# Depthwise-tap placement in the attention stage and the stage order of the MLP, in a fused four-layer fp32 image kernel

### What is the reference?

```python
# attention: q = elu(x @ Wq + b) + 1; k likewise; rope on both
z   = 1.0 / (einsum('bnhd,bhd->bnh', qh, kmean) + 1e-06)
out = einsum('bnhd,bhde->bnhe', qr, kv) * z[..., None]
ta  = out + dwconv3x3(v, lepe_w, lepe_b)                 # "lepe"
t   = shortcut + ta * act_res @ outproj_w + outproj_b
# MLP
t   = t + dwconv3x3(t, cpe2_w, cpe2_b)                   # "cpe2"
tn2 = layernorm(t, n2_g, n2_b)                           # over channels
t   = t + gelu(tn2 @ fc1_w + fc1_b) @ fc2_w + fc2_b      # 128 -> 512 -> 128
# the layer after: a binary 3x3 convolution of sign(t)
```

### What was edited?

Three things change.

- lepe, in the attention stage: the taps left and right of the centre (`bank_tap`) are added by VectorE into the PSUM pair that holds numerator and convolution, after the convolution, and no longer into the SBUF tile of the centre tap ahead of it. The lags of the stage are larger by one, and the lists are reordered.
- cpe2, in the MLP stage: taps 1 and 2 were multiplied by ScalarE into tiles of their own and added to the chain by GpSimd. Now VectorE does them in the chain like taps 3 to 8, with one accumulator tile for each parity of the block.
- The lists of the MLP stage are reordered, and lags of the norm, the up products, the down products and the sign are shorter by one for most of their parts. The next image's layers start at step 15 in place of 16.

```diff
-TERM_TAPS = (1, 2)
-VECTOR_TAPS = (3, 4, 5, 6)
-CHAIN = 1 + len(TERM_TAPS) + len(VECTOR_TAPS)
+VECTOR_TAPS = (1, 2, 3, 4, 5, 6)
+CHAIN = 1 + len(VECTOR_TAPS)
...
-        def chain_tile(conv, n, p):
-
-            return region_tile(0, 2 * n + p)
+        def chain_tile(p):
+
+            return region_tile(0, p)
...
-                def add_term(conv, n):
-                    def stage(b, p):
-                        g.wait_ge(term_done[n], termed(i, b))
-                        g.wait_ge(tap_done[n - 1], tapped(i, b))
-                        g.tensor_tensor(chain_tile(conv, n, p), chain_tile(conv, n - 1, p), chain_tile(conv, n, p),
-                                        ALU.add).then_inc(tap_done[n], 1)
-                    return stage
...
-                pipelined(g, NB, [(3, ta), (1, turned)])
-
-                taps = [add_term("cpe2", tap) for tap in TERM_TAPS]
-                pipelined(g, NB, [(0, tap) for tap in taps])
+                pipelined(g, NB, [(2, turned), (3, ta)])
...
-                def term(conv, n, k, used):
-
-
-                    def stage(b, p):
-                        if n == TERM_TAPS[-1]:
-                            a.wait_ge(used, done(i, b - 2))
-                        else:
-                            a.wait_ge(tap_done[n + 1], tapped(i, b - 2))
-                        a.activation(by_row(chain_tile(conv, n, p)), prow(k, b, *TAPS[n]), ACT.Copy,
-                                     scale=tap_weight(conv, TAPS[n])).then_inc(term_done[n], 1)
-                    return stage
+                def first_tap(b, p):
+
+                    a.wait_ge(g_t, done(i, b - 2))
+                    a.wait_ge(f2_t2, done(i, following(b)))
+                    a.activation(by_row(chain_tile(p)), prow(1, b), ACT.Identity, scale=tap_weight("cpe2", TAPS[0]),
+                                 bias=col("cpe2_b")).then_inc(tap_done[0], 1)
...
-                pipelined(a, NB, [(0, query_exp), (1, reciprocal), (1, lepe_centre)])
+                pipelined(a, NB, [(3, lepe_centre), (0, query_exp), (1, reciprocal)])
...
-                tap, first, second = terms("cpe2", 1, 0, f2_t2, g_t)
-                mlp = [(4, gelu(0)), tap, (6, sign), (4, gelu(1)), first, second, (4, gelu(2)), (3, g_root),
-                       (4, gelu(3)), (2, g_squares)]
+                mlp = [(5, sign), (3, gelu(0)), (0, first_tap), (3, gelu(1)), (2, g_squares), (3, gelu(2)),
+                       (2, g_root), (3, gelu(3))]
...
-                pipelined(pe, NB, [(0, query), (1, denominator), (2, attend), (3, project), (2, convolve)])
+                pipelined(pe, NB, [(3, attend), (3, convolve), (4, project), (0, query), (1, denominator)])
...
-                mlp = [(4, up(0)), (5, down(3)), (4, up(1)), (4, down(0)), (4, up(2)), (4, down(1)),
-                       (3, g_variance), (4, up(3)), (4, down(2)), (2, g_centre)]
+                mlp = [(3, up(0)), (4, down(3)), (3, up(1)), (2, g_centre), (3, up(2)), (2, g_variance),
+                       (3, down(0)), (3, up(3)), (3, down(1)), (3, down(2))]
...
+                def bank_tap(n):
+
+                    def stage(b, p):
+                        if n == 1:
+                            v.wait_ge(f2_conv, done(i, b))
+                        else:
+                            v.wait_ge(side_taps, sided(i, "lepe", b, 1))
+                        v.scalar_tensor_tensor(out=rows_of(pair(4)),
+                                               in0=prow(0, b, *TAPS[n]).rearrange("p (a r) w -> p a r w", a=2),
+                                               scalar=tap_weight("lepe", TAPS[n]), in1=rows_of(pair(4)),
+                                               op0=ALU.mult, op1=ALU.add).then_inc(side_taps, 1)
+                    return stage
+
                 def add_taps(b, p):
                     v.wait_ge(side_taps, sided(i, "lepe", b, 2))
-                    v.wait_ge(f2_conv, done(i, b))
+                    v.wait_ge(f2_centre, done(i, b))
                     v.wait_ge(f2_out, done(i, b - 2))
                     v.tensor_tensor(halves(tile(2 + p)), halves(tile(4 + p)), pair(4), ALU.add).then_inc(f2_lepe, 1)
...
-                left = side_tap("lepe", 0, 4, 1, f2_centre)
-                right = side_tap("lepe", 0, 4, 2, f2_centre)
-                pipelined(v, NB, [(2, left), (2, right), (0, query_phi), (1, weigh), (3, residual2), (2, add_taps)])
+                pipelined(v, NB, [(1, query_phi), (2, weigh), (3, bank_tap(1)), (3, bank_tap(2)), (3, add_taps),
+                                  (4, residual2)])
...
-                taps = [chain_tap(v, i, "cpe2", tap, 1, lambda p: chain_tile("cpe2", 2, p)) for tap in VECTOR_TAPS]
-                mlp = [(1, taps[0]), (1, taps[1]), (5, x3), (1, taps[2]), (1, taps[3]), (1, tap_7), (1, tap_8),
-                       (3, g_normalise)]
+                taps = [(1, chain_tap(v, i, "cpe2", tap, 1, chain_tile)) for tap in VECTOR_TAPS]
+                mlp = [(4, x3)] + taps + [(2, g_normalise), (1, tap_7), (1, tap_8)]
...
-                middle(i, [(16, begin(i + 1, True)), (16 + NB, conv_run(i + 1))])
+                middle(i, [(15, begin(i + 1, True)), (15 + NB, conv_run(i + 1))])
```

More of the change, by code:

```diff
@@ L250, in sided @@
             return i * (6 * NB) + (b * 2 + (convs.index(conv) * 2 * NB + taps))
-        def termed(i, b):
-            return i * NB + (b + 1)
         groups = {"fc1_b": 4, "taps": 36, "l1taps": 6, "l1_D": 4, "fc1_o": 4}
@@ L395, in build @@
         borders = sem("borders")
-        term_done = {n: sem(f"term_done{n}") for n in TERM_TAPS}
         tap_done = [sem(f"tap_done{n}") for n in range(CHAIN)]
@@ L407, in credit @@
             for n, s in enumerate(tap_done):
-                if owner == ("a" if n == 0 else "g" if n in TERM_TAPS else "v"):
+                if owner == ("a" if n == 0 else "v"):
                     eng.sem_inc(s, CREDIT)
@@ L870, in middle @@
                 norm_run = [(0, turned), (2, root), (1, squares)]
-                def first_tap(conv, k, tile_of, free):
-                    def stage(b, p):
-                        free(b)
-                        a.activation(by_row(tile_of(p)), prow(k, b), ACT.Identity, scale=tap_weight(conv, TAPS[0]),
-                                     bias=col(conv + "_b")).then_inc(tap_done[0], 1)
-                    return stage
[L880 to L887, removed]
-                def term(conv, n, k, used):
-                    def stage(b, p):
-                        if n == TERM_TAPS[-1]:
-                            a.wait_ge(used, done(i, b - 2))
-                        else:
-                            a.wait_ge(tap_done[n + 1], tapped(i, b - 2))
-                        a.activation(by_row(chain_tile(conv, n, p)), prow(k, b, *TAPS[n]), ACT.Copy,
-                                     scale=tap_weight(conv, TAPS[n])).then_inc(term_done[n], 1)
-                    return stage
+                def first_tap(b, p):
[3 more added lines that the diff above has]
+                                 bias=col("cpe2_b")).then_inc(tap_done[0], 1)
                 def squares(b, p):
@@ L1019, in _ @@
             with a.Fori(0, B - 1, 1) as i:
-                middle(i, [(16, [(3, silu_z(i + 1)), (0, relus(i + 1)), (0, scale_out(i, lambda p: 5))]),
-                           (16 + NB, conv_run(i + 1))])
+                middle(i, [(15, [(3, silu_z(i + 1)), (0, relus(i + 1)), (0, scale_out(i, lambda p: 5))]),
+                           (15 + NB, conv_run(i + 1))])
             middle(B - 1, [])
@@ L1325, in _ @@
             with pe.Fori(0, B - 1, 1) as i:
-                middle(i, [(16, [(3, xz(i + 1)), (0, l0(i + 1)), (0, l3(i, lambda p: 5, 1))]), (16 + NB, conv_run(i + 1))])
+                middle(i, [(15, [(3, xz(i + 1)), (0, l0(i + 1)), (0, l3(i, lambda p: 5, 1))]), (15 + NB, conv_run(i + 1))])
             middle(B - 1, [])
@@ L1639, in residual2 @@
                     last.then_inc(f2_t2, 1)
-                left = side_tap("lepe", 0, 4, 1, f2_centre)
-                right = side_tap("lepe", 0, 4, 2, f2_centre)
-                pipelined(v, NB, [(2, left), (2, right), (0, query_phi), (1, weigh), (3, residual2), (2, add_taps)])
+                pipelined(v, NB, [(1, query_phi), (2, weigh), (3, bank_tap(1)), (3, bank_tap(2)), (3, add_taps),
+                                  (4, residual2)])
                 def tap_7(b, p):
-                    acc = by_row(chain_tile("cpe2", 2, p))
+                    acc = by_row(chain_tile(p))
                     v.wait_ge(tap_done[-1], tapped(i, b))
@@ L1654, in tap_8 @@
                     v.scalar_tensor_tensor(out=by_row(flat(3, b)), in0=prow(1, b, *TAPS[8]),
-                                           scalar=tap_weight("cpe2", TAPS[8]), in1=by_row(chain_tile("cpe2", 2, p)),
+                                           scalar=tap_weight("cpe2", TAPS[8]), in1=by_row(chain_tile(p)),
                                            op0=ALU.mult, op1=ALU.add).then_inc(g_t, 1)
```

### What does the profiler show before the change?

The page is one execution under the profiler, slowest core; times in us unless marked ns, Lnnn a source line. Parts: engine busy times, 40 slices in busy tenths (PEclk is TensorE's granted clock), DMA queues, the critical chain, the costliest instruction groups (busy, mean ns, idle before and its releaser), DMA issues.

```text
span 3665.6 us, 54188 instructions
## 1 busy us (share of the span) xinstructions
PE 2985.8 (81%) x17884; PEld 1609.4 (44%) x17884; DVE 2420.4 (66%) x2565; ACT 2283.3 (62%) x2585; POOL 970.9 (26%) x564
## 2 busy tenths in 40 slices
PE   3788876969988877778998888686989988769699
PEld 2444335435544434434554443443555444354355
DVE  5677557875559647687465965768736686577771
ACT  2787545467679645447777874643857876454484
POOL 0035003631005401462101530245300152025430
PEclk9999998979999999889999999987999999989799
DMA  2001473500200257440020044652002005555101
GB/s 69 15 1 40 120 206 113 155 9 0 71 25 0 58 138 205 122 112 9 0 95 1 0 116 126 185 145 62 9 18 78 0 0 151 142 168 138 37 0 52
DMA packets 137265, 274.30 MB, mean 75 GB/s; under 512 B 17219, under 2 KB 93702, under 8 KB 137094
## 3 DMA queue, kind: packets, MB, share of 16 engines
q1 hardware_dynamic: 137094, 272.01, 26.8%
HBM read 194.07 MB, written 77.88 MB: 74 GB/s over the span
## 4 chain that ended last, share of the span: by engine, by line
PE 55%; DVE 20%; issue 10%; ACT 9%; DMA 3%; POOL 1%; DVEq 1%; SPq 1%; ACTq 0%; POOLq 0%
PE psum L1052 31%; PE psum L1313 5%; PE psum L1072 5%; DVE work L1491 5%; PE psum L1103 3%; PE psum L1120 3%; DVE region L1592 2%; DVE psum L1482 2%; DVE region L276 2%; DVE work L1476 2%; PE psum L1123 2%; DMA work<-scratch_dwc 2%; PE psum L1271 2%; PE psum L1272 2%; DVE region L1536 1%
## 5 line engine op out<-in xcount | busy, mean ns | idle before, releaser
L1546 DVE SCALAR_TENSOR_TENSOR work<-region,cols,work 128x768 f32<-128x768 f32 x288 | 397.9, 1382 | 16.1 <-DVE work L1546 8.0
L698 POOL TENSOR_TENSOR work<-work,region 128x768 f32<-128x768 f32 x96 | 174.4, 1816 | 503.9 <-DVE work L1476 503.9
L722 POOL TENSOR_TENSOR region<-region 128x768 f32<-128x768 f32 x96 | 204.8, 2136 | 375.5 <-ACT region L897 369.7
L1052 PE MATMUL psum<-region,m_cen 128*128 128x384 f32 (+1 forms) x384 | 162.8, 550 | 172.2 <-DVE region L1660 64.0
L1052 PE MATMUL psum<-region,m_fc 128*128 128x384 f32 (+1 forms) x768 | 283.2, 492 | 10.5 <-ACT work L1004 10.5
L1313 PE MATMUL psum<-work,m_fc 128*128 128x384 f32 x768 | 282.7, 492 | 0.0
L1052 PE MATMUL psum<-work,m_avg 128*128 128x384 f32 x576 | 226.9, 519 | 15.1 <-ACT work L859 7.2
L276 DVE SCALAR_TENSOR_TENSOR region<-region,cols 128x768 f32<-128x768 f32 x192 | 223.8, 1166 | 22.3 <-POOL region L722 10.6
L1004 ACT ACTIVATE work<-psum,cols 128x768 f32<-128x768 f32 x192 | 172.9, 900 | 89.5 <-PE psum L1052 87.4
L1052 PEld LDWEIGHTS psum<-region,m_fc 128*128 128x128 f32 x768 | 144.4, 192 | 121.1 <-ACT work L1004 36.6
L1313 PEld LDWEIGHTS psum<-work,m_fc 128*128 128x128 f32 x768 | 142.1, 190 | 112.5 <-DVE region L1664 22.2
(11 more groups left out here) (233 smaller groups left out, 7360.5 us busy)
## 6 DMA issues: line engine op xcount, KB each, us to landing
work<-scratch_cpe SPq DMA_DIRECT2D x192, 196.0 KB, 4.0
work<-scratch_dwc SPq DMA_DIRECT2D x192, 196.0 KB, 4.1
work<-scratch_lepe SPq DMA_DIRECT2D x192, 196.0 KB, 3.8
region<-in_tab_ch SPq DMA_DIRECT2D x48, 768.0 KB, 5.5
region<-in_x SPq DMA_DIRECT2D x48, 384.0 KB, 3.3
region<-in_tab_tok SPq DMA_DIRECT2D x48, 384.0 KB, 3.3
out<-work SPq DMA_DIRECT2D x48, 384.0 KB, 2.3
scratch_cpe<-region SPq DMA_DIRECT2D x44, 392.0 KB, 4.3
```

The lines of the kernel that those rows point to most:

```text
L698: g.tensor_tensor(tile(2 + p), tile(p), flat(2, sweep_block(sweep, b)), ALU.mult).then_inc(c["du"], 1)
L722: g.tensor_tensor(chain_tile(conv, n, p), chain_tile(conv, n - 1, p), chain_tile(conv, n, p), ALU.add).then_inc(tap_done[n], 1)
L1052: last = pe.matmul(psum[:, bank + s, 0:HC], weights[:, :], moving(s), start=(n == 0), stop=(n == len(terms) - 1))
L1546: v.scalar_tensor_tensor(out=by_row(tile(acc + p)), in0=prow(k, b, *TAPS[n]), scalar=tap_weight(conv, TAPS[n]), in1=by_row(tile(acc + p)), ...
```

### What were the times without the change?

| | |
|---|---|
| time, median of 3 | 3672.01 us (3662.38 to 3674.88) |
| the profiled execution: time / span | 3667.39 us / 3665.6 us |
| TensorE matmul busy | 2985.8 us (81%) |
| VectorE busy | 2420.4 us (66%) |
| ScalarE busy | 2283.3 us (62%) |
| GpSimd busy | 970.9 us (26%) |
| granted TensorE clock, mean | 0.935 |
| chain that ended last | PE 55%, DVE 20%, issue 10%, ACT 9%, DMA 3% |

### What did the forecast say?

TensorE was taken to pace the steady MLP before, ScalarE's gelu, table and root chain to bound it after. 17 + 6 - 2 = 21 us per image, about 82 us for four, gave 3590 us, range 3558 to 3632.

### Faster or slower?

The edit saved 2.4% of the run time.

| | before | after |
|---|---|---|
| time, median | 3669.35 us (3662.38 to 3674.88) | 3584.52 us (3580.37 to 3590.67) |
| ratio | 1 | 0.9764 (95% interval 0.9740 to 0.9787) |
| span of the profiled execution | 3665.6 us | 3579.5 us |
| MLP fill, mean of four images | 36.7 us | 20.8 us |
| first GELU to last fc2 residual, mean of four images | 162.1 us | 157.1 us |

The change is faster by 85 us. The first line of the page after says what work went: GpSimd lost 240 us of busy time and ScalarE 78, and VectorE, which took over both, has 100 us less too.

A forecast was written before the change was run, and what follows sets the result against it.

The forecast's parts named there:

- The fill: Start of each image's MLP stage: about 36 us with TensorE idle before the first up product, 17 us saved per image.
- the prediction's stretch: MLP start, first image: from 736 to the first up product at 771.9, about 36 us; after the change about 19 us.
- the start of the chain: First MLP block: VectorE's eight taps, 1.02 us each undisturbed, end about 9.5 us into the stage.
- dividing 8.33 us by three: First MLP block: centring and variance cost about 2.8 us each at the low clock, from 8.33 us for three products.
- The steady block: MLP stage: one block takes 13.6 us before and 13.1 us after, 6 us saved for twelve blocks.
- most of the slack: Steady MLP block before the change: mostly TensorE's wait for the normalisation that frees its banks.
- ScalarE's chain of GELU, table load, root, table load, GELU: Steady MLP block after the change: this chain on ScalarE bounds it at 13.1 us.
- a longer drain: End of the attention stage: the drain grows by some 2 us per image, because taps stand between convolution and bank release.
- the strongest way to a slower kernel: Attention: PSUM taps take 2.3 us each, TensorE waits over 2 us in 48 blocks, about 3695 us; slower overall 0.06.
- 17 + 6 - 2 = 21 us: Saving per image: 17 us at the MLP start, 6 us in twelve blocks, less 2 us of attention drain.
- the 82 of the prediction: Whole kernel: about 82 us saved, from 21 us for each of four images.

### Why the time fell by 85 us, and how far the prediction had the reasons

The main cause is the new order and the shorter lags of the MLP stage. Alone, with the taps still split among three engines, they brought 58 of the 85 us: the kernel took 3617.71 us where the one before took 3676.14 on the same chip. Moving two taps from ScalarE and GpSimd to VectorE brought about 24 us alone (3651.92 us), all of it at the start of the stage. Moving the lepe taps to PSUM brought nothing that the runs resolve: with the old attention stage put back the ratio to before was 0.9765 (0.9733 to 0.9797), with the new one 0.9764.

*The fill.* The prediction said that TensorE idles for about 36 us of each image while the first tap chains run, and that this falls by 17 us, since GpSimd leaves the chain and the lags are shorter. Measured from the last attention residual to the first GELU: 36.7 to 20.8 us, 15.9 us saved. That is not quite the prediction's stretch. By its own ends, from ScalarE's first centre tap to the first up product, it was 36.8 before and 21.9 after, as means of four images, where it said 36 and 19: 14.9 us saved and not 17. The mechanism is that of the prediction, and both halves of it count, from residual to GELU: with only the two taps moved the fill lost 5.1 us, with only order and lags changed 10.1 us. What a lag costs was shown by putting the up products one step later with all else kept: the fill grew by 9.3 us and the time by 31 us. The first block's norm was as early as in the changed kernel, 17.6 us after the last residual in both, but TensorE works through its list in order, and the centring and variance of the second block, which now stood ahead of the first up product, waited for that block's eight taps, about 8.3 us. The step that was too good is the start of the chain: it counted VectorE's taps from the end of ScalarE's centre tap, which starts at 736.1 us and takes 1.0. VectorE's first tap comes only at 740.0, behind the last attention residual, which waits for the last projection. From there the pieces fit: eight taps took 8.4 us, and centring and variance 2.93 us each, where the prediction had 2.8 from dividing 8.33 us by three; that stretch held two whole products and parts of two others.

*The slowed taps.* Next to GpSimd's adds four taps took 8.55 us; without them six took 6.28. The tap instruction reads two tensors from SBUF, and so does GpSimd's add. The Trainium skill, page "SBUF — State Buffer", section "Who interferes with whom", says that a VectorE instruction with two SBUF inputs contends with a GpSimd instruction that reads SBUF, and one with at most one SBUF input, outside VectorE's two-port modes, does not; by this the trace agrees twice: a tap in SBUF took 2.33 us during GpSimd's work, and a tap whose accumulator lies in PSUM took 1.02 us with a GpSimd multiplication under way. It holds for the rest of them too: of the 192 cpe2 taps 3 to 6 in the kernel before, 140 had no GpSimd instruction beside them and took at most 1.02 us, and the 20 that took over 2 us all had one. In the changed kernel 77 of the 96 taps on PSUM had one beside them, and none took longer than 1.03 us.

*The steady block.* The prediction took the block from two centring products of the first blocks, 13.6 us, and forecast 13.1 us, bound by ScalarE's chain of GELU, table load, root, table load, GELU. The 13.1 us came true, but the block before was mis-sized: the six blocks in the middle, with the sign and the first tap both under way, take 14.0 us. TensorE's two waits of 0.6 us in each of them, for the normalisation and for the fc2 residual, are gone with the new order, and remain when only the taps are moved; the prediction put most of the slack down to the first of them, which is about half of it. So a block in the middle gains 0.9 us and not 0.5. That did not make the stage shorter by more than forecast, 5.0 us for each image against 6, because something is given back in three of the four images: their first up products run at a granted clock of 0.57, mostly at the lower of the two levels (1.2 GHz), where the second one takes 2.93 us, and the part from the first GELU on is 4.4 us shorter than before. In the fourth image the clock is 0.80 there, the second one takes 1.56 us, and the part is 6.7 us shorter. So the longer block before and the slow first block missed in opposite directions. As for the bound, TensorE has ten products of 1.29 us in a block, 12.9 of 13.1 us, and the first up product of a block starts right behind the last GELU of the block before (in the first image at 839.32, the GELU ending at 839.18). The two chains are about equally long; that ScalarE's alone is the limit is not shown. The two table loads of a block take 1.28 us each in the trace; the Trainium skill, page "ScalarE: Activation LUTs", section "What ACT_TABLE_LOAD costs", states about 1283 ns, and the trace agrees. That section of the Trainium skill adds a drain of about 1380 ns and gives about 2.66 us for every switch to a different set. There the trace differs, and it decides: in the changed kernel the exponential ended at 850.06 us, the load ran from 850.08 to 851.36, and the GELU started at 851.38, so that the switch took 1.3 us.

*Attention.* The prediction expected 2 us lost to a longer drain, and saw the strongest way to a slower kernel in taps of 2.3 us on PSUM. The taps took 1.02 us, two taps and the sum 3.3 us beside three products, and the loss isn't there either: from the first query to the last residual the stage took 123.9 us before and 123.8 us after, as means of four images. VectorE's 22 us less of work in the stage bought nothing; TensorE was busy for 114 of its 129 us.

*The sum.* Forecast: 17 + 6 - 2 = 21 us for each image, which is 84 us for four and not the 82 of the prediction. Measured: 15.9 + 5.0 + 0 = 20.9 us. That the total is so close is partly luck: fill and steady blocks gave 2.1 us less than forecast, and attention did not cost the 2 us.

### What carries over to other kernels?

In a pipeline over few blocks (here 12) the start of the stage is worth as much attention as the steady block: here three quarters of the gain came from it. A lag larger than the data needs makes the first product of the last stage wait, in its engine's own order, for a whole further block of the slowest early stage; ask of each lag what stands ahead of it in the list at the first step. Take the length of a steady block from blocks in the middle of the loop, in which every stage is active.

### What did the runs show of the hardware that was not expected?

With the shorter fill TensorE's first up products were slower. In the changed kernel, first image, the granted clock was 0.56 from 739 to 758 us, with TensorE busy for 5.9 of 19 us, and still 0.57 in the 8 us in which the first up products ran; in the kernel before, with the first up products 13.8 us later, it was 0.87 from 771.8 to 776.0 us, just behind the first of them.

The price can be read inside one kernel, as the images of one execution differ. In three images of the changed kernel the second up product took 2.93 us and the first block, from its first GELU to the next block's, 15.4 to 15.5 us. In the fourth image the clock was higher (0.80 in the 8 us from the first up product), the second up product took 1.56 us and the first block 13.0 us:

```profile
3380.75:3388.75 8.00, 6.90 (x16) 3.50 (x17) 7.79 (x9) 3.90 (x5) 0.00 (x0) 0.80 0.00 0
```

```profile
3384.78 1.56 PE L1011 MATMUL psum<-region,m_fc 128*128 128x384 f32 x4 [0.99 <-ACT work L964]
```

With the old attention stage put back, the second image has a clock of 1.00 there and a first block of 13.0 us, the other three 15.2 to 15.7 us. So the low clock costs about 2.4 us where it falls on the first up products, three images of four in the changed kernel. Why the low clock falls there in one image and not in another stays open.
